# Keys moved inside SBUF, affine columns ahead of the first scaled tokens, and other fillers in a conditioned transformer layer

## The diff under test

The keys of groups 1 to 3 go from `k_hi` and `k_lo` straight into the rows of `k_st`, in 12 transfers a group, with no copy in DRAM. The scale and shift columns `gb` are computed between the first two weight splits, ahead of `scale_tokens(0)`; the third weight split and the stacking matrices come between the token splits; the fourth L0 stands between T 0 and T 1; the warming ahead of T 0 and T 1 is gone. Two maxima of group 1 stand ahead of the first turn, two more behind it, and two in every step. Values follow every step instead of every second one. Half of the turned maxima is placed by VectorE. The last group's sums come two steps earlier, and one more score step stands ahead of the projections. The busy matmuls change in number and place.

```diff
-WARM_TURNS = (6, 6, 0, 0)
+WARM_TURNS = (0, 0, 0, 0)
-BUSY_STEP, BUSY_LAST_GROUP = 2, 8
+BUSY_STEP, BUSY_TURN, BUSY_LEAD, BUSY_GROUP, BUSY_LAST_START, BUSY_LAST_GROUP, BUSY_CLOSE = 3, 5, 3, 6, 2, 5, 5
...
-        prep = [("L0", 0), ("L0", 1), ("L0", 2), ("T", 0), ("T", 1), ("L0", 3), ("Q",), ("K", 0, 0), ("stack_q", 0),
+        prep = [("L0", 0), ("L0", 1), ("L0", 2), ("T", 0), ("L0", 3), ("T", 1), ("Q",), ("K", 0, 0), ("stack_q", 0),
...
-        LEAD = 2
-        SUM_STEP = 3
+        LEAD, LEAD_TURN = 4, 2
+        SUM_STEP = 2
...
-        LAST_SUM_STEP = 2
-        COPY_STEP = 1
...
+        LAST_SUM_STEP = 0
...
-        first_items = max_items(0) + [("turn", 0)] + later[:LEAD]
+        first_items = max_items(0) + later[:LEAD_TURN] + [("turn", 0)] + later[LEAD_TURN:LEAD]
...
-            def load_k(g):
...
+            def move_k(g, part):
+
+                src = (k_hi, k_lo)[part]
+                for p in range(GP * g, GP * (g + 1)):
+                    j, first = 2 * DH * p // P, 2 * DH * p % P
+                    for e in range(2):
+                        for i in range(COPIES):
+                            if K_COPIES[i] == part:
+                                rows = slice(HALF * e + MAX_ROWS + i, HALF * e + TILE_ROWS, COPIES)
+                                sp.dma_start(k_st[rows, p, :].bitcast(f32),
+                                             src[first + DH * e:first + DH * (e + 1), j, :].bitcast(f32)
+                                             ).then_inc(k_loaded[g], 16)
...
+            act.dma_start(cond_bc[:, :], cond.partition_broadcast(P)).then_inc(cond_loaded, 16)
             act.dma_start(x_t[0][:, :, :], xt[0].rearrange("p (k t) -> p k t", k=KT)).then_inc(x_loaded[0], 16)
             act.dma_start(gw[:, :, :], gwt).then_inc(cond_loaded, 16)
-            act.dma_start(cond_bc[:, :], cond.partition_broadcast(P)).then_inc(cond_loaded, 16)
...
+            def place_upper(g):
+
+                wait_ring_filled(dve, ("turn", g))
+                src = ring_bank(("turn", g))[max_rows(1), :].rearrange("r (p t) -> r p t", p=GP)
+                nc.vector.tensor_copy(q_st[max_rows(1), GP * g:GP * (g + 1), :], src).then_inc(upper_placed, 1)
...
+            def busy_rows(first, e, count):
+
+                for n in range(count):
+                    rows = half_rows((e + n) % 2)
+                    nc.tensor.matmul(score_bank(first + (e + n) % 2), q_st[rows, 0, 0:P], k_st[rows, 0, 0:CW],
+                                     start=True, stop=True)
...
+                        busy(dst, BUSY_LEAD if g == 1 else 0)
+                        pe.wait_ge(k_loaded[g], 16 * K_MOVES)
...
+                    if item[1] == 0:
+                        busy(dst, BUSY_TURN)
                     pe.wait_ge(max_split, item[1] + 1)
...
-                    busy(ring_bank(item), BUSY_LAST_GROUP)
-                scores(s)
+                    pe.wait_ge(probs_ready, 2 * (FULL - 1))
+                    busy_rows(2 * s, 0, BUSY_LAST_START)
+                if s - 2 not in TURNS:
+                    scores(s)
+                if s - 1 in TURNS:
+                    scores(s + 1)
+                if s in TURNS:
+                    values(s - 1)
                 for item in step_items[s]:
                     fill_ring(item)
-                    if s < FAST_STEPS:
+                    if s < FILLED_STEPS:
                         if s:
-                            pe.wait_ge(probs_ready, 2 * s - 1)
-                        busy(score_bank(2 * (s + 1)), BUSY_STEP)
+                            pe.wait_ge(probs_ready, 2 * s)
+                        busy_rows(2 * (s + 1), 1 - item[3] % 2, BUSY_STEP)
+                if s and s % NT == 0:
+                    pe.wait_ge(o_copied, s // NT)
+                    busy(O_BANK, BUSY_GROUP if s < FULL else BUSY_LAST_GROUP)
...
             scores(CLOSING + 1)
             last_sums(0)
+            scores(CLOSING + 2)
             for g in range(LAST):
                 project(g, 0)
             project_last(0)
-            scores(CLOSING + 2)
...
+            pe.wait_ge(probs_ready, 2 * (STEPS - 1))
+            busy(score_bank(2 * (STEPS - 2)), BUSY_CLOSE)
             turn_own(0)
```

More of the change, by code:

```diff
@@ L125, in build @@
         scr_q = nc.dram_tensor("scr_q", (D, COPIES, OWN), f32, kind="Internal").ap()
-        scr_k = nc.dram_tensor("scr_k", (D, COPIES, SEQ), f32, kind="Internal").ap()
-        prep = [("L0", 0), ("L0", 1), ("L0", 2), ("T", 0), ("T", 1), ("L0", 3), ("Q",), ("K", 0, 0), ("stack_q", 0),
+        prep = [("L0", 0), ("L0", 1), ("L0", 2), ("T", 0), ("L0", 3), ("T", 1), ("Q",), ("K", 0, 0), ("stack_q", 0),
                 ("T", 2), ("stack_k", 0, 0), ("T", 3), ("stack_q", 1), ("V", 0), ("stack_k", 0, 1), ("K", 1, 0),
@@ L151, in max_items @@
             return [("max", g, half, u) for half in range(HALVES) for u in range(UNITS)]
-        FAST_STEPS, FAST_RATE = 2, 3
+        FILLED_STEPS = 2
         TURN_LAG = 2
-        LEAD = 2
-        SUM_STEP = 3
+        LEAD, LEAD_TURN = 4, 2
+        SUM_STEP = 2
         SCALE_LAG = 3
-        LAST_SUM_STEP = 2
-        COPY_STEP = 1
-        values_at = {s: [s - 3, s - 2] for s in range(3, FULL + 2, 2)}
-        values_at[FULL + 2] = [FULL, FULL + 1]
-        values_at.update({s: [s - 1] for s in range(FULL + 3, STEPS + 1)})
+        LAST_SUM_STEP = 0
         LAST_SCALE_LAG = 2
@@ L171, in build @@
                 step_items[s].append(("turn", turn_at[s]))
-            n = FAST_RATE if s < FAST_STEPS else 2
-            for item in later[taken:taken + n]:
+            for item in later[taken:taken + 2]:
                 step_items[s].append(item)
@@ L177, in build @@
                     turn_at[min(s + TURN_LAG, NT * item[1] - 1)] = item[1]
-            taken += n
+            taken += 2
             if NT < s < FULL and s % NT == SUM_STEP:
@@ L186, in build @@
         mixed = {("V", 0): (2, 0), ("stack_k", 0, 1): (0, 1), ("K", 1, 0): (2, 1), ("K", 0, 1): (2, 0), ("K", 1, 1): (2, 2),
-                 ("V", 1): (2, 2), ("V", 2): (0, 1), ("V", 3): (2, 0)}
+                 ("V", 1): (2, 2), ("V", 2): (0, 3), ("V", 3): (2, 0)}
         def first_count(step):
@@ L193, in build @@
         TURN_STEP = prep[[n > first_items.index(("turn", 0)) for n in counts].index(True)]
+        TURNS = sorted(turn_at)
         ring = first_items + [i for s in range(STEPS) for i in step_items[s]]
@@ L229, in build @@
         q_saved = sem("q_saved")
-        k_saved = [sem(f"k_saved{j}") for j in range(KT)]
         q_loaded, ones_loaded = sem("q_loaded"), sem("ones_loaded")
@@ L235, in build @@
         max_joined, max_rounded, max_split = sem("max_joined"), sem("max_rounded"), sem("max_split")
+        upper_placed = sem("upper_placed")
         scores_filled, probs_ready, pv_done = sem("scores_filled"), sem("probs_ready"), sem("pv_done")
@@ L245, in build @@
         residuals_added, out_ready, stored = sem("residuals_added"), sem("out_ready"), sem("stored")
+        K_MOVES = GP * 2 * COPIES
         k_order = [step for step in prep if step[0] == "K"]
@@ L357, in _ @@
                              ).then_inc(zeros_loaded, 16)
[L360 to L365, removed]
             def save_q():
                 sp.wait_ge(q_hi_ready, 1)
-                lows = [save(scr_q[t * P:(t + 1) * P], q_hi[:, t, :], q_lo[:, t, :], q_saved, Q_COPIES)
-                        for t in range(KT)]
+                for t in range(KT):
+                    hi = q_hi[:, t, :].bitcast(f32).unsqueeze(1).to_broadcast([P, 2, OWN])
+                    sp.dma_start(scr_q[t * P:(t + 1) * P, 0:2, :], hi).then_inc(q_saved, 16)
                 wait_evacuated(sp, "Q")
[L372 to L384, removed]
+                for t in range(KT):
+                    sp.dma_start(scr_q[t * P:(t + 1) * P, 2:3, :], q_lo[:, t, :].bitcast(f32).unsqueeze(1)
+                                 ).then_inc(q_saved, 16)
             q_rows = scr_q.rearrange("(p e d) i t -> e (d i) p t", e=2, d=DH)
-            k_rows = scr_k.rearrange("(p e d) i t -> e (d i) p t", e=2, d=DH)
             def load_q():
@@ L393, in load_q @@
                                  ).then_inc(q_loaded, 16)
-            def load_k(g):
[L396 to L399, removed]
+            def move_k(g, part):
[9 more added lines that the diff above has]
+                                             ).then_inc(k_loaded[g], 16)
             save_q()
-            save_k(0, 0)
             load_q()
[L405 to L412, removed]
+            sp.wait_ge(k_hi_ready, k_order.index(("K", 1, 0)) + 1)
+            move_k(1, 0)
+            wait_evacuated(sp, "K", 0, 0)
+            wait_evacuated(sp, "K", 1, 0)
+            move_k(1, 1)
+            sp.wait_ge(k_hi_ready, 2 * NCH)
+            move_k(2, 0)
+            sp.wait_ge(k_cut, NCH)
+            move_k(2, 1)
+            for part in range(2):
+                move_k(3, part)
             wait_preparation(sp)
@@ L535, in _ @@
             spread_recips(1)
```

(59 more changed lines are left out.)

## The computation

```python
x = x + rotate(x)                        # quaternion rotation of each token, a 256x256 matrix from q_right and cond
n = g1 * x * rsqrt(mean(x*x) + eps) + b1 # g1, b1: conditioned scale and shift, (t @ w.T + b)
q, k, v = n @ Wq.T, n @ Wk.T, n @ Wv.T   # 16 heads of 16
x = x + (softmax(q @ k.T / 4) @ v) @ Wo.T
n = g2 * x * rsqrt(mean(x*x) + eps) + b2
x = x + (silu(n @ gate_w.T) * (n @ hid_w.T)) @ out_w.T   # hidden 1024
```

## Baseline

| | |
|---|---|
| time, median of 3 runs | 138.29 us (136.84 to 140.61) |
| profiled execution | 138.35 us, span of its slowest core 136.6 us |
| spans of its 8 cores | 127.9 to 136.6 us |
| busy share of the slowest core | PE 91%, VectorE 54%, ScalarE 52%, GpSimd 33% |
| chain that ended last | TensorE 68%, VectorE 15%, ScalarE 5% |

### Profiler output for the unedited kernel

One profiled execution on the slowest core, in us unless ns is written; L12 is line 12 of the kernel. 1 busy time (PEld: TensorE's weight loads), 2 busy tenths in 40 slices (PEclk: granted clock), 3 DMA queues, 4 the chain that ended last, 5 costly groups with the idle time before them and its releaser, 6 DMA issues.

```text
span 136.6 us, 2674 instructions; the slowest of 8 cores (127.9 to 136.6 us)
## 1 busy us (share of the span) xinstructions
PE 124.0 (91%) x994; PEld 90.4 (66%) x994; DVE 73.9 (54%) x164; ACT 71.4 (52%) x166; POOL 45.1 (33%) x55
## 2 busy tenths in 40 slices
PE   5999898999989999999899998998949999979992
PEld 5988785755567554365454545576736889969990
DVE  0547996866773774734868786400032027454551
ACT  3005389534433643556757895787735723534440
POOL 6216434751429200000021895296086200020000
PEclk9999999999999995555999999999995599999999
DMA  2987105876299499997000000000000000000101
GB/s 71 245 281 270 44 6 194 276 149 252 25 205 363 122 198 161 287 389 336 0 0 0 5 0 0 0 5 0 7 2 0 0 0 0 5 0 0 41 4 38
DMA packets 5861, 13.59 MB, mean 100 GB/s; under 512 B 808, under 2 KB 2560, under 8 KB 5720
## 3 DMA queue, kind: packets, MB, share of 16 engines
q1 hardware_dynamic: 5272, 12.47, 32.0%
q10 hardware_dynamic: 576, 0.95, 2.0%
HBM read 9.10 MB, written 4.19 MB: 97 GB/s over the span
## 4 chain that ended last, share of the span: by engine, by line
PE 68%; DVE 15%; ACT 5%; issue 4%; DMA 3%; POOL 3%; ACTq 0%; DVEq 0%; POOLq 0%
PE psum L960 14%; PE psum L1068 10%; PE psum L1226 10%; PE psum L1122 9%; PE psum L1107 9%; DVE half_max L838 5%; PE psum L1140 4%; DMA qc<-in_coef 3%; PE psum L971 3%; PE psum L1073 2%; DVE xs L786 2%; ACT prob L696 1%; PE psum L990 1%; PE psum L1081 1%; PE psum L1169 1%
## 5 line engine op out<-in xcount | busy, mean ns | idle before, releaser
L838 DVE TENSOR_REDUCE half_max<-psum 128x1 f32<-128x512 f32 x64 | 40.8, 685 | 18.3 <-PE psum L1068 18.1
L696 ACT ACTIVATE prob<-psum 128x512 f32<-128x512 f32 x64 | 33.9, 605 | 17.9 <-PE psum L1107 17.7
L1068 PE MATMUL psum<-k_st,q_st 50*128 50x512 f32 x64 | 21.4, 488 | 1.9 <-DVE half_max L838 1.7
L1107 PEld LDWEIGHTS psum<-q_st,k_st 50*128 50x128 f32 x160 | 14.3, 219 | 9.1 <-issue 5.0
L1107 PE MATMUL psum<-q_st,k_st 50*128 50x256 f32 (+1 forms) x160 | 19.1, 338 | 0.1
L1226 PE MATMUL psum<-yn,f_rows 128*128 128x128 f32 x128 | 17.0, 276 | 0.0
L1226 PEld LDWEIGHTS psum<-yn,f_rows 128*128 128x128 f32 x128 | 15.7, 191 | 0.3 <-issue 0.2
L1122 PE MATMUL psum<-prob,v_sb 128*32 128x256 f32 x192 | 15.4, 447 | 0.0
L1068 PEld LDWEIGHTS psum<-k_st,q_st 50*128 50x128 f32 x64 | 9.2, 206 | 8.5 <-DVE half_max L838 4.5
L445 POOL TENSOR_TENSOR inv_rms<-ms_eps,neg_half 128x2 f32<-128x2 f32 (+1 forms) x6 | 4.3, 722 | 18.4 <-ACT ms_eps L563 18.3
L966 PE MATMUL psum<-ident 128*128 128x128 f32 x47 | 8.4, 347 | 1.6 <-POOL ident L426 1.6
(11 more groups left out here) (130 smaller groups left out, 213.9 us busy)
## 6 DMA issues: line engine op xcount, KB each, us to landing
f_rows<-in_ft SPq DMA_DIRECT2D x1, 3072.0 KB, 16.8
k_st<-scr_k SPq DMA_DIRECT2D x6, 384.0 KB, 7.1
scr_k<-k_hi SPq DMA_DIRECT2D x4, 512.0 KB, 6.2
scr_k<-k_lo SPq DMA_DIRECT2D x4, 256.0 KB, 6.2
w_raw<-in_wt SPq DMA_DIRECT2D x3, 256.0 KB, 8.7
q_st<-scr_q SPq DMA_DIRECT2D x2, 288.0 KB, 5.8
x_t<-in_xt ACTq DMA_DIRECT2D x1, 512.0 KB, 6.4
x_t<-in_xt SPq DMA_DIRECT2D x1, 512.0 KB, 9.5
```

The costliest lines, as they stand in the source:

```text
L696: nc.scalar.activation(prob[:, unit % PROBS, :], score_bank(unit), ACT.Exp, scale=DH ** -0.5).then_inc(probs_ready, 1)
L838: nc.vector.tensor_reduce(out=half_max[:, g % 2, u // 2, u % 2, half:half + 1], in_=ring_bank(item), axis=AX.X, op=ALU.max).then_inc(ring_ ...
L1068: last = nc.tensor.matmul(dst, q_st[half_rows(e), p, t * P:(t + 1) * P], k_st[half_rows(e), p, half * 512:(half + 1) * 512], start=True, s ...
L1107: last = nc.tensor.matmul(score_bank(unit)[:, n * width:(n + 1) * width], k_st[half_rows(e), p, kt * P:(kt + 1) * P], q_st[half_rows(e), p ...
```

## A guess before measuring

TensorE was taken as the bound, with its clock and gaps on top. At full clock 127.9 - 1.5 - 1.6 - 0.8 + 1.7 - 0.4 = 125.3 us; 2.9 us of lost clock gave 128.2 us, range 123.0 to 135.0 us.

## Timing with the edit

Faster: a run takes 6.9% less time than it did.

The changed kernel took 128.04 us, median of 4 runs (127.86 to 128.34); the kernel before took 139.45 us beside it (136.84 to 140.83). The ratio is 0.931, with a 95% interval of 0.922 to 0.940. In the kernel before, and in experiments that take fillers away, the cores that lose the clock change from run to run, so for those kernels the range of all runs is given.

The account below looks back on a forecast made before the run.

Parts of the forecast that it names:

- most of the 8.7 us between the slowest core and the one at full clock: Slowest core, 136.6 us against 127.9 us at full clock: fillers where TensorE paused would bring most of 8.7 us back.
- a third, 2.9 us: Lost clock expected to stay on the slowest core, since not all eight cores would regain it: 2.9 us.
- TensorE paused before its clock fell: Reason given for regaining most of the 8.7 us: the fillers stand at those pauses.
- Early scale and shift columns: Preparation: columns take 2.4 us of VectorE's chain; placed ahead of the first scaled tokens, credited with minus 1.5 us.
- The last group's sums two steps earlier: Last group: earlier sums, and a score step filling the wait for the split outputs, claimed minus 1.6 us.
- Maxima ahead of the first turn: Ahead of the first turn: maxima fill TensorE's wait for GpSimd, claimed minus 0.8 us.
- fillers there that "lie in waits": Busy matmuls before the turns: claimed to fall inside existing waits, so the sum charged nothing for them.
- Fillers at the group starts and ahead of the last group: Six busy matmuls at each of two group starts, plus 1.7 us; three fewer at the last, minus 0.4 us.
- The keys' trip through DRAM: Moving keys without DRAM: the trip was not on the chain, so the move itself gains nothing.
- The way that the prediction named to the other side: Key transfers land after group 1's maxima are due; TensorE stalls some 5 us, clock falls as before: about 141 us.

## Looking back

### Why the prediction was right in its time and wrong in several of its terms

**The main cause.** The time fell by 8% in the comparison behind it (128.04 against 139.45 us) mostly because TensorE's clock no longer falls in the main loop and the closing part. On the slowest core of the profiled runs (136.6, then 126.1 us) 6.7 of the 10.5 us are clock, and 3.8 us are work and waits. What holds the clock is the fillers, matmuls whose results nobody reads, together with the new order of the closing part. With every filler at zero and all else as changed, the kernel took 143.5 us (128.77 to 148.32); with only the first stretch's fillers gone, those from 40 to 48 us, 132.35 us, and its clock fell at 45 to 48 us; with only the later ones gone 135.57 us, and its clock fell at 61 to 88 us. With the fillers kept and the last group's sums two steps late again it took 133.31 us, and the clock fell at 94 to 96 us on seven of eight cores. Even the fastest run of each of these four (128.77, 129.80, 132.37 and 132.83 us) is longer than the slowest of the changed kernel (128.34 us). The fillers' charge at full clock is 2.1 to 3.0 us; 13 us at half clock cost one core 5.7 us.

**That most of the 8.7 us between the slowest core and the one at full clock would come back** was right, and so were the direction and the time (128.2 us predicted, 128.04 us measured). How near the time came is luck. The sum starts from a core's span, 127.9 us, and is read as a time, but the profiled time is 1.8 us longer than the span of the slowest core, before (138.35 against 136.6 us) and after (127.86 against 126.1 us). As a span 128.2 us is 2.1 us too long, 1.2 us of it at full clock (125.3 against 124.1 us) and 0.9 us in the remainder of lost clock; the 1.8 us left out cancel most of that. The prediction left a third, 2.9 us, as a remainder of the old falls. Measured were 2.0 us between the slowest core and core 0, and none of it is an old fall: it is a new one from 9 to 13 us, which the change itself made. Fillers stand where the old falls began, and there the clock stayed at 1.00 on all eight cores of the profiled run. That TensorE paused before its clock fell holds only for short waits: ahead of the fall at 51 us none was longer than 0.3 us.

**Early scale and shift columns, computed on VectorE ahead of the first scaled tokens, minus 1.5 us**: wrong in sign as it was built. The prediction read 2.4 us of VectorE's chain and did not look at what had to be loaded earlier for it. The new place did pay, 0.9 us from the first rotation matmul to the first scores on core 0 (36.26 us with late columns, 35.35 us with early ones). But the small transfer of `cond` went ahead of the first tokens in ScalarE's queue; on core 0 the tokens landed 7.9 us after their issue instead of 5.3 us, and the first rotation matmul came at 9.11 instead of 7.17 us. With tokens and columns back in the old order the tokens landed 4.9 us after their issue and the kernel took 126.24 us, 1.8 us less. Why a transfer of 32 KB costs the 512 KB behind it so much is not shown. The Trainium skill, "DMA: Bandwidth & Descriptors", section "Issuing engines are not separate DMA queues", says that transfers started by different engines run on the same 16 DMA engines and interleave. The trace agrees: the DMA engines' share was 0.99 from 4 to 9 us on core 0, with transfers from SyncE and ScalarE under way.

**The last group's sums two steps earlier, with a score step in the wait for the split outputs, minus 1.6 us**: right as a wait, too small as a whole. That wait, 1.6 us before, is gone, and the closing part became 2.2 us shorter on a core at full clock. Undoing this one step cost 5.3 us (133.31 - 128.04), since the clock falls behind the wait.

**Maxima ahead of the first turn, minus 0.8 us, and fillers there that "lie in waits"**: the wait went, but eight fillers of about 0.15 us took its place, more than the wait was. Without any filler 0.4 us of that wait is left, so the maxima alone were worth about half of what was forecast. The preparation became 1.4 us longer in all (first scores at 43.06, then 44.46 us on core 0); without fillers core 1, at full clock, reached them at 43.64 us instead of 44.30, so 0.7 us of this is fillers.

**Fillers at the group starts and ahead of the last group, plus 1.3 us net**: not measured as such, since the old fillers were never taken away alone. The runs show another split than the sum's. The first stretch's fillers, which the sum had at nothing, cost 1.1 us: cores at full clock end at 122.8 us without them and at 123.9 us with them, by medians over all runs. The later ones cost 1.4 us (122.5 us without them). Five of them in the closing part and two at the last group's start are no term of the sum.

**The keys' trip through DRAM, nothing gained by its end**: open. It was not on the chain before, as the prediction said. In the new order it is felt: with the keys through DRAM again TensorE waited 0.4 to 1.1 us for them on three of eight cores, and the kernel took 129.34 us (128.45 to 129.95), 1.3 us more than the changed one. The ratios to the kernel before, 0.925 (0.912 to 0.939) and 0.931 (0.922 to 0.940), overlap, and the slowest core there lost its time to a fall at 9 us. The way that the prediction named to the other side, moved keys landing too late, did not occur.

**A missing term: the main loop, minus 3.0 us.** The sum had nothing for the values in every step and the half of the turned maxima on VectorE. On core 0 the loop went from 41.90 to 38.87 us; TensorE's idle time in it fell from 2.86 to 1.32 us (length less busy time), and the waits for the row maxima, in the kernel before

```profile
PE psum L1068 <- DVE half_max L838: 1.9, 6, 0.3
```

are gone. The other 1.5 us are busy time: two maxima went from the loop into the preparation, and 20 fillers there gave way to 26 others, 14 of them on 50 rows, which start together with the maxima. Which of these edits brought how much is not shown. At full clock the sum said 125.3 us, and core 0 ended at 124.1 us: errors of opposite sign (columns and fillers one way, loop and closing part the other) cancelled in part.

### What to carry to other kernels

Where cores of one program end far apart with different mean clocks, price the clock first: find where each fall begins, and look at how full TensorE was in the stretch ahead of it. Fillers must stand in each thin stretch, since those of one stretch do not protect the next, and real work moved into a gap is better than a filler: in the closing part the fillers alone did not hold the clock. Before moving a computation earlier, look at what its inputs displace in the load queue: a transfer that only VectorE needs should not go ahead of the one that TensorE starts with. Here the columns' new place gained 0.9 us and the later tokens lost 1.6 us.

### What the runs showed of the hardware that was not expected

A fall of the clock here needs no single long pause. The slowest core of the kernel before lost its clock at 51 us, and no wait of TensorE in the 5 us ahead of that was longer than 0.3 us. These 5 us on that core, then on core 0, which kept the clock (us, length, busy time and count of PE, PEld, DVE, ACT, POOL, granted clock, DMA share, GB/s):

```profile
46.00:51.00 5.00, 4.70 (x27) 2.83 (x27) 3.71 (x7) 2.05 (x4) 0.00 (x0) 1.00 0.73 138
...
46.00:51.00 5.00, 4.69 (x33) 2.87 (x37) 3.87 (x7) 2.86 (x6) 0.00 (x0) 1.00 0.95 179
```

The two are alike, so the busy time ahead does not decide alone which core falls, and what does is not shown. Over all runs the difference is plain: with the fillers none of 32 cores in four runs had a mean clock under 0.98; without any filler 30 of 48 in six runs had. Once fallen, the clock stayed at half (1.2 GHz) for about 3 us (near 47 us on one core of the kernel without fillers) to 18 us (from 87 us without the later fillers) while TensorE was busy nearly all the time. The Trainium skill, "TensorE: Matmul & The Clock Gate", section "HAM oscillation — how this bites in real kernels", tells of a kernel whose waits for transfers between bursts of matmuls throw the clock back again and again. The trace agrees on the fall between two levels, 1.00 and 0.50, and differs in the waits, which were as short as 0.3 us here.

Filling a stretch with real work also kept the clock: with the last group's sums late TensorE was busy for 6.59 of 8 us (86 to 94 us) on core 0, and the clock fell behind it there and on six other cores; with early sums it was busy for 7.99 of 8 us or more on every core, and the clock stayed on all.

The same program without fillers ran from 128.77 to 148.32 us in six runs, a spread of 19.55 us, against 0.48 us in four runs with them. The fillers bought steadiness as much as speed.
